# Routed expert blocks: another order of ScalarE's, VectorE's and GpSimd's work, and of the work on batch 1

## The diff under test

ScalarE, in a routed block j: before, it made the weight head of block j + 2, copied the turned tokens of j + 2, made Gelu of j, and copied the turned hidden rows of j. Now it copies the turned tokens of j + 2, makes Gelu of j, copies the turned hidden rows of j - 1, and then makes the weight head of j + 2. VectorE: the rest of the tokens is made for block j + 2, before for j + 1. GpSimd: the wait for the rows of block j (`y_ready`) comes after the register read and the waits for earlier scatters. In the shared part, GpSimd's power for the gate of batch 1 (`rstd_first(1)`) comes ahead of the last weight rest, and ScalarE and VectorE split the first two turned tiles of batch 1 ahead of one hidden head and one hidden rest.

```diff
@@ -570,9 +570,10 @@
                 pool.tensor_tensor(acc[:, lt], acc[:, lt], xb[0][:, lt], ALU.add).then_inc(s["x1_ready"], 1)
             rstd_second(0)
             pool.wait_ge(s["xn_ready"], LT)
-            for c in range(2, 6):
+            for c in range(2, 5):
                 weight_rests(c)
             rstd_first(1)
+            weight_rests(5)
             base(0)
             rstd_second(1)
             rstd_first(2)
@@ -620,7 +621,6 @@
                 if j == 0:
                     pool.wait_ge(s["early_stored"], 16 * NT // 2)
                     pool.wait_ge(s["late_stored"], 16 * NT // 2)
-                pool.wait_ge(s["y_ready"], j + 1)
                 if j >= 2:
                     pool.wait_ge(s["y_odd" if j % 2 else "y_even"], 16 * (j // 2))
                 if 0 < j < 3:
@@ -630,6 +630,7 @@
                         pool.wait_ge(s["bar_made"], 5)
                     landed = pool.value_load(blk_wait[0:1, j:j + 1], min_val=16, max_val=16 * NBLK)
                     wait_apart(pool, s["y_even" if j % 2 else "y_odd"], landed)
+                pool.wait_ge(s["y_ready"], j + 1)
                 pool.indirect_dma_start(out=out, out_offset=bass.IndirectOffsetOnAxis(ids[:, j:j + 1], 0),
                                         in_=y_sb[j % RING], in_offset=None, compute_op=ALU.add).then_inc(
                                             s["y_odd" if j % 2 else "y_even"], 16)
@@ -810,8 +811,9 @@
                     act.activation(gates_of[b][:, ec], xb[b % 2][:, ec], ACT.Silu, bias=shift[:, ec:ec + 1],
                                    scale=rstd[:, ec:ec + 1]).then_inc(s["gate_ready"], 1)
 
-            def turn_normed(b):
-                for i, lt in enumerate(TILES[b]):
+            def turn_normed(b, places=range(LT)):
+                for i in places:
+                    lt = TILES[b][i]
                     act.wait_ge(s["xnt_ready"], b * LT + i + 1)
                     if b >= 2:
 
@@ -857,8 +859,9 @@
             copy_scores(0)
             copy_logits(0, 0)
             gelu(3)
+            turn_normed(1, range(2))
             hidden_heads(2)
-            turn_normed(1)
+            turn_normed(1, range(2, LT))
             hidden_heads(3)
             gates(2)
             gelu(4)
@@ -919,10 +922,12 @@
             def step(j, round_, r):
 
                 if not isinstance(j, int) or j + 2 < NBLK:
-                    weight_head(j + 2, (r + 2) % RING, round_ + (r + 2) // RING)
                     turn_tokens(j + 2, r % 2)
                 hidden_gate(j, r % 2)
-                turn_hidden(j, r % 2)
+                if not isinstance(j, int) or j >= 1:
+                    turn_hidden(j - 1, (r - 1) % 2)
+                if not isinstance(j, int) or j + 2 < NBLK:
+                    weight_head(j + 2, (r + 2) % RING, round_ + (r + 2) // RING)
 
             act.wait_ge(s["blocks_ready"], 2)
             turn_tokens(0, 0)
@@ -938,6 +943,7 @@
                     step(RING * jj + r, jj, r)
             for j in range((NBLK - 2) // RING * RING, NBLK):
                 step(j, j // RING, j % RING)
+            turn_hidden(NBLK - 1, (NBLK - 1) % 2)
 
 
         @block.vector
@@ -1118,9 +1124,10 @@
                     dve.tensor_scalar(xn[b % 2][:, lt], acc[:, b * LT + lt], meanvar2[:, lt, 0:1], rstd2[:, lt:lt + 1],
                                       ALU.subtract, ALU.mult).then_inc(s["xn_ready"], 1)
 
-            def token_rests(b):
-
-                for i, lt in enumerate(TILES[b]):
+            def token_rests(b, places=range(LT)):
+
+                for i in places:
+                    lt = TILES[b][i]
                     dve.wait_ge(s["xnt_copied"], b * LT + i + 1)
                     cols = slice(lt * P, (lt + 1) * P)
                     dve.tensor_tensor(one_pass(x_rest[b % 2][:, :, cols]), ps[:, SIDE_BANK[lt]].rearrange("p (k n) -> p k n", n=P),
@@ -1309,8 +1316,9 @@
             normed(1)
             hidden_rests(1)
             hidden_shared(3)
+            token_rests(1, range(2))
             hidden_rests(2)
-            token_rests(1)
+            token_rests(1, range(2, LT))
             hidden_rests(3)
             first_stats(2)
             add_shared(0, early)
@@ -1403,11 +1411,9 @@
                                          op0=ALU.mult, op1=ALU.add).then_inc(s["y_ready"], 1)
 
             def step(j, round_, r):
-                if isinstance(j, int) and j == 1:
-                    token_rest(2, 0)
                 hidden_bias(j, r % 2)
-                if not isinstance(j, int) or 1 < j < NBLK - 1:
-                    token_rest(j + 1, (r + 1) % 2)
+                if not isinstance(j, int) or j + 2 < NBLK:
+                    token_rest(j + 2, r % 2)
                 hidden(j, r % 2)
                 if not isinstance(j, int) or j >= 4:
                     add_bias(j - 2, (r - 2) % RING, round_ + (r - 2) // RING)
```

## The program it belongs to

```python
x = x + xattn(ctx_1024, layernorm(x), ...)      # scan over 512 steps, 4 batches
h = layernorm(x)                                # [4, 512, 512]
aff = sigmoid(h @ wa)                           # wa [512, 16]
topk_p, topk_i = top_k(aff, 2)
topk_p = topk_p / sum(topk_p)
...
y = gelu(h @ g[e] + gb[e]) * (h @ w1[e] + b1[e])  # g, w1 [512, 256], exact gelu
expert_e = y @ w2[e] + b2[e]                      # w2 [256, 512]
x = x + shared + sum_e combine[e] * expert_e
```

## Where the time went without the edit

| | |
|---|---|
| time, median of 3 | 877.4 us (876.62 to 882.0) |
| time of the profiled execution | 879.89 us |
| span of the profile | 877.7 us |
| mean granted clock of TensorE | 0.969 |
| TensorE busy | 784.8 us (89%) |
| VectorE busy | 669.4 us (76%) |
| GpSimd busy | 553.9 us (63%) |
| ScalarE busy | 524.3 us (60%) |
| TensorE busy from 600 to 640, 640 to 680, 680 to 720 us | 39.62, 39.81, 38.57 us |
| TensorE busy from 840 to 877 us | 20.73 of 37 us |
| ScalarE's waits for the turned hidden rows, 600 to 870 us | 125.8 us in 46 waits |
| ScalarE's waits for weights to land (L908), 600 to 870 us | 7.1 us in 6 waits |

### Profiler output for the unedited kernel

The page is one execution under the profiler, slowest core; times in us unless marked ns, Lnnn a source line. Parts: engine busy times, 40 slices in busy tenths (PEclk is TensorE's granted clock), DMA queues, the critical chain, the costliest instruction groups (busy, mean ns, idle before and its releaser), DMA issues.

```text
span 877.7 us, 16086 instructions
## 1 busy us (share of the span) xinstructions
PE 784.8 (89%) x4384; PEld 587.4 (67%) x4385; DVE 669.4 (76%) x860; ACT 524.3 (60%) x884; POOL 553.9 (63%) x348
## 2 busy tenths in 40 slices
PE   6963799999999988998899999999999999999992
PEld 3622688888888877887777878886555555555550
DVE  4999999999999998999596759545656656565561
ACT  3896899999999999995332532023444333443330
POOL 9551399989999999999815560221434744454432
PEclk9975799999999999999999999999999999999996
DMA  6010311111141113201220121255558877876663
GB/s 183 1 55 0 106 52 62 56 54 51 59 157 49 49 49 109 60 14 49 97 96 1 49 90 55 96 228 238 115 142 242 215 208 186 186 196 177 159 139 48
DMA packets 35384, 91.65 MB, mean 104 GB/s; under 512 B 8716, under 2 KB 9228, under 8 KB 32000
## 3 DMA queue, kind: packets, MB, share of 16 engines
q1 hardware_dynamic: 23360, 65.50, 21.8%
q0 software_dynamic: 11968, 25.44, 14.3%
HBM read 122.24 MB, written 21.36 MB: 164 GB/s over the span
## 4 chain that ended last, share of the span: by engine, by line
PE 41%; DVE 17%; SPq 14%; issue 9%; POOL 8%; ACT 6%; DMA 3%; DVEq 0%; ACTq 0%; POOLq 0%
DVE r L1051 12%; PE ps L1451 6%; PE ps L1554 5%; PE ps L1453 5%; PE ps L1452 5%; POOL r L527 5%; PE ps L1577 5%; SPq L390 4%; SPq L391 3%; SPq L392 3%; PE ps L1790 3%; PE ps L1555 3%; SPq L393 3%; PE ps L1809 2%; POOL split L532 2%
## 5 line engine op out<-in xcount | busy, mean ns | idle before, releaser
L527 POOL TENSOR_TENSOR r<-r,mem 128x1024 f32<-128x1024 f32 x127 | 297.8, 2378 | 34.7 <-DVE r L1051 34.1
L1051 DVE TENSOR_TENSOR_SCAN r<-r,ps 128x1024 f32<-128x1024 f32 x128 | 286.8, 2277 | 9.7 <-issue 9.0
L752 ACT ACTIVATE r<-mem,nega 128x511 f32<-128x511 f32 x256 | 167.0, 715 | 1.8 <-DVE r L1051 1.7
L1554 PE MATMUL ps<-ident,mem 128*128 128x128 f32 x768 | 130.4, 279 | 28.4 <-DVE r L1051 21.7
L1577 PE MATMUL ps<-ident,r 128*128 128x128 f32 x1024 | 132.5, 273 | 3.7 <-DVE r L1081 2.4
L767 ACT ACTIVATE mem<-mem,b_turned 128x512 f32<-128x512 f32 x192 | 124.8, 715 | 8.6 <-PE ps L1555 8.0
L1554 PEld LDWEIGHTS ps<-ident,mem 128*128 128x128 f32 x768 | 87.4, 142 | 53.8 <-issue 52.8
L1577 PEld LDWEIGHTS ps<-ident,r 128*128 128x128 f32 x1024 | 115.8, 141 | 4.3 <-DVE r L1081 2.6
L1555 PE MATMUL ps<-mem 128*128 128x128 f32 x512 | 99.7, 277 | 0.0
L917 ACT COPY mem<-ps 128x256 f32<-128x256 f32 x47 | 17.5, 373 | 128.4 <-PE ps L1798 125.8
L1451 PE MATMUL ps<-split 128*128 128x512 f32 x216 | 87.3, 404 | 4.3 <-issue 1.7
(11 more groups left out here) (209 smaller groups left out, 1263.7 us busy)
## 6 DMA issues: line engine op xcount, KB each, us to landing
r<-in_r_up SPq DMA_DIRECT2D x47, 1024.0 KB
mem<-in_r_down SPq DMA_DIRECT2D x47, 512.0 KB
mem<-cm_rows SPq DMA_DIRECT2D x64, 256.0 KB, 3.2
mem<-in_r_b SPq DMA_DIRECT2D x4, 2048.0 KB, 12.3
out<-acc POOLq DMA_DIRECT2D x17, 256.0 KB, 2.9
r<-in_x SPq DMA_DIRECT2D x4, 1024.0 KB, 4.9
xn_scratch<-r SPq DMA_DIRECT2D x16, 256.0 KB, 2.7
mem<-in_ctx_t SPq DMA_DIRECT2D x4, 512.0 KB, 7.3
```

The costliest lines, as they stand in the source:

```text
L527: pool.tensor_tensor(state[:, k % 2, ec:ec + 2], state[:, k % 2, ec:ec + 2], c, ALU.mult).then_inc(s["weighed"], 1)
L752: act.activation(decay[:, k % 2, ec, 1:L], delta[:, b, ec, 1:L], ACT.Exp, scale=nega[:, ec, n:n + 1]).then_inc(s["decay_ready"], 1)
L1051: dve.tensor_tensor_scan(state[:, half, ec:ec + 2].rearrange("p e l -> p (e l)"), decay[:, half, ec:ec + 2].rearrange("p e l -> p (e l)"), ...
L1554: pe.transpose(ps[:, ec, lt * P:(lt + 1) * P], dbu_t[:, k % 2, lt, ec * P:(ec + 1) * P], ident[:])
```

## A guess before measuring

The prediction took TensorE to set the pace in the routed blocks where nothing else is late, at 5.49 us a block. From 877.4 us it took 3, 1 and 0.4 us, giving 873.0 us, range 866 to 879 us.

## On the chip

Change in run time: -0.76%.

| | before | after |
|---|---|---|
| time, median of 9 runs | 879.54 us (876.62 to 882.0) | 872.72 us (869.18 to 875.09) |
| ratio after / before | | 0.9924, 95% interval 0.9902 to 0.9946 |
| profiled execution, its span | 879.89 us, 877.7 us | 874.77 us, 873.0 us |
| TensorE busy | 784.8 us | 784.0 us |
| block 0, block 3, block 46 on TensorE | 594.25, 607.62, 853.00 us | 593.49, 606.56, 849.48 us |

The change makes the kernel 0.76% faster, 6.7 us by the ratio. (The median of 877.4 us known before the change was of 3 runs; with 9 runs it is 879.54 us.) The block times are the starts of the last part of the up product as the timeline has them; the chain puts the same starts up to 0.2 us later, as it counts a piece from the end of the matmul before it.

What follows compares the result with a forecast made beforehand.

Steps and rivals of the forecast that it cites:

- The token split and the weight head, with ScalarE's work behind it, hold up TensorE: Routed blocks: the late token split and ScalarE's 2.31 us wait for weights, a plain source of the 9.2 us loss.
- Of the 9.2 us lost in the routed blocks about 3 us, a third, are won: Routed blocks: 43 blocks took 5.70 us each against 5.49 us possible; the looser order wins about 3 us.
- SyncE, with its own register reads, is behind, and the change doesn't remove that: Weight loads: SyncE, waiting 0.3 us in 162 us, is filled by its register reads; this source of loss stays.
- About 1 us around batch 1: Before the routed blocks: two turned tiles done earlier win about 1 us of a 1.66 us wait after turning tokens.
- 0.4 us from GpSimd's later wait: Last scatters: GpSimd's register reads get out of their way, under 1 us, counted as 0.4 us.
- Strongest way to a loss: SyncE alone sets the rate, and the hidden copy behind the next Gelu costs 0.1 us in each block: Routed blocks: the 3 us return as weight waits, the hidden copy costs 4.7 us over 47 blocks; 880.7 us.

## Afterwards

### Why the prediction was right, and which term was too small

The kernel went from 879.5 to 872.7 us, 0.76% faster (95% interval 0.54% to 0.98%). The main cause is the order of ScalarE's and VectorE's work in the routed blocks. In the kernel before, ScalarE made Gelu of a block only behind the weight head and the token copy of a later one. VectorE waited 56.1 us in 44 times for Gelu between 600 and 870 us (3.8 us in 12 after), and it split the tokens just ahead of the up product that needs them, with its other work in front. So 21 of the 43 steps from block to block after block 3 took more than 5.55 us, where TensorE alone needs 5.49 us, most of them by 0.1 to 0.7 us. The new order of these two engines alone brings 7.7 us (872.91 us, 6.1 to 9.4 us by the interval), as much as the whole change.

That the forecast time, 873.0 us, and the measured one, 872.7 us, agree to 0.3 us is luck. The forecast started from 877.4 us, the median of three runs, where nine gave 879.5 us, and it took off 4.4 us where the change is worth 6.7 us: the two misses cancel.

- **"The token split and the weight head, with ScalarE's work behind it, hold up TensorE": right, and both are needed.** ScalarE's order alone brought 4.0 us, VectorE's alone 1.6 us, both 7.7 us. With VectorE's alone a weight head that waited 4.15 us for a load still held back token copy and Gelu, and made one step of 9.84 us. The reading of the example was wrong in one point. The forecast put the late token split at 707.36 us and ScalarE's wait of 2.31 us for weights ahead of 708.06 us together as one source, but the tokens of that split had been copied by 702.26 us: VectorE's own work had held it up. The wait cost the next step, by way of Gelu, for which VectorE then waited 2.37 us.
- **"Of the 9.2 us lost in the routed blocks about 3 us, a third, are won": the term that was mis-sized.** The new order alone measured 7.7 us. The forecast took SyncE's lateness for a cap on all that the order could win. They are two separate losses that add up: a register read less in each of SyncE's loads (it then loads expert 0 each time) brings 5.4 us with the old order (881.1 to 875.7 us in the medians of one session, 4.5 us by the ratio) and 5.5 us with the whole change (872.7 to 867.2 us in the medians of two sessions, 5.9 us by the ratios), and the order brings 5.6 us where no load is late (875.7 to 870.1 us). One profiled pair of executions misled here too: it shows only 2.8 us from block 0 to block 46, since the profile after happened to have 7.2 us in five late-load steps; its execution took 874.77 us, where nine took 869.18 to 875.09 us.
- **"SyncE, with its own register reads, is behind, and the change doesn't remove that": right.** It waited 0.3 us from 624 to 786 us before and not at all after. ScalarE's waits for up weights grew from 7.1 to 24.7 us, and five long steps from block to block are left. With one of three register reads less in each load, SyncE waited 43 us in the same stretch, no step was longer than 5.55 us and the time was 867.2 us. The Trainium skill, DMA: Bandwidth & Descriptors, "Issuing engines are not separate DMA queues", says that starting DMAs from more engines only saves the issuing sequencer's time, "which is usually small relative to the DMA itself". By that little would be to win in SyncE's program. Here the measurement decides otherwise: what SyncE runs for one load, its register reads included, took 2.88 us on average from 702.41 to 713.94 us, two loads for each block are 5.76 us, more than the block's 5.49 us, and one read of three less was worth 5.5 us with the same bytes moved.
- **"About 1 us around batch 1": too small by about half, and for one of two reasons.** From the end of the scan to block 0 the two profiled kernels with the new order around batch 1 (the changed one, with and without one of SyncE's register reads) took 1.5 to 1.8 us less than the six with the old one (the kernel before and five that change only the routed blocks or SyncE's reads). The two tiles turned earlier took the wait after the turning of the tokens from 1.66 to 1.06 us, 0.6 us. The larger part was left out of the forecast: TensorE's product behind the turning of the gates of batch 1 waited 0.91 us in all six and 0 and 0.21 us in the two, and it came 1.1 us sooner after the turning of the gates of batch 0 began. That fits GpSimd's power for batch 1, on which the gates hang and which now comes ahead of the last weight rest; no run moved that power alone.
- **"0.4 us from GpSimd's later wait": too small by the trace.** A late scatter began 0.27 us after its rows were ready, before 1.36 us, and the end came 23.5 and 24.2 us after the start of the last part of block 46's up product in the two profiled kernels with GpSimd's new order, 24.7 to 25.4 us in the six with the old one. In the timings this part and the one around batch 1 were together 1.5 to 2.9 us without late loads, with intervals that overlap, and they can't be seen with late loads.
- **"Strongest way to a loss: SyncE alone sets the rate, and the hidden copy behind the next Gelu costs 0.1 us in each block": the first half came in part, the second not at all.** The waits for weights did grow, but the time fell. The hidden copy is needed by the down product of the next step only, and the steps without a late load are 5.48 to 5.50 us.

TensorE's busy time tells nothing of all this: 784.8 us before, 784.0 us after, 781.7 us with one register read less in each of SyncE's loads, at 12 us less of time. The Trainium skill, Perfetto Trace Analysis, "Identifying the Most-Contended Engine", warns that matmul busy time is a poor measure of how near a kernel is to its bound; the traces agree. The distance from one block to the next was the measure that worked.

### What to carry to other kernels

On an in-order engine that serves several blocks at once, put the work whose input may be late (here the head of weights still on their way) behind the work that another engine will need first; else one late transfer holds up blocks that don't need it. Measure a steady loop by the distances of one mark from round to round: here many small excesses were an order of work and few large ones a late transfer, and the two added up and could be won separately. One profiled execution can lie at either end of a kernel's times, so take the worth of a change from many runs and the mechanism from the profile. Look also at the engine that only issues transfers: it does no work that counts as busy, and still its program can be as long as the round.

### What the runs showed of the hardware

A read of one number from SBUF into a register of SyncE took 0.27 us in the median and up to 1.09 us, and each brings index arithmetic of about 0.15 to 0.17 us. The profile of the kernel after, line L390, SyncE: duration ns least/median/most, first and last start us.

```profile
L390 SPq FUSED_REGOPS  x164: 13/169/709, 557.2 to 844.3; - x164
L390 SPq TENSOR_LOAD <-blk_e x94: 3/272/1089, 556.7 to 844.0; - x94
```

With three such reads, the check of a semaphore and the issue itself, one weight load takes SyncE 2.5 to 3.4 us, even where the load is skipped; the reads with their arithmetic are about 1.3 us of it, an estimate from these medians (3 x (0.27 + 0.16) us). In the kernel before the loads were issued at 702.41, 705.80, 708.32, 710.96 and 713.94 us, two for each block. The first three were skipped: the trace has no packets of theirs, and the issue took 0.08 to 0.10 us, against 0.35 us for a load that moves weights. Why some of the reads take 0.9 us and more where most take 0.27 us, no run here settles.

The times were closer together without the late loads: 866.24 to 867.64 us in four runs of the changed kernel with one register read less in each of SyncE's loads, against 869.18 to 875.09 us in nine of the changed kernel.
